# Three normalisations and the gate tables go from VectorE to ScalarE in a fused two-layer recurrence with mixture FFNs

**Profile.** How to read it: one execution, slowest core, us unless ns; L and a number is a source line. 1 busy time by engine, 2 the same in 40 slices (tenths; PEclk the granted TensorE clock), 3 DMA queues, 4 the chain that set the end, 5 groups by cost and what they waited for, 6 DMA issues and landing times.

```text
span 967.0 us, 35373 instructions
## 1 busy us (share of the span) xinstructions
PE 913.1 (94%) x11796; PEld 757.3 (78%) x11796; DVE 815.7 (84%) x5130; ACT 463.5 (48%) x2786; POOL 233.5 (24%) x582
## 2 busy tenths in 40 slices
PE   5699999999999999999999999999999999999987
PEld 4577788888788888888888888887888788887777
DVE  4767788899999989998999999998999898877654
ACT  4233444455555555555555555555555554443333
POOL 2512021323232232313141413232231312110110
PEclk9899999999999999999999999999999999999999
DMA  8000000000000000000000000000000000000000
GB/s 243 6 2 4 3 4 3 5 2 2 8 3 8 3 8 3 7 3 8 3 8 2 5 5 3 8 2 8 3 7 3 5 2 5 2 6 2 5 1 7
DMA packets 12294, 10.15 MB, mean 11 GB/s; under 512 B 2032, under 2 KB 11088, under 8 KB 12112
## 3 DMA queue, kind: packets, MB, share of 16 engines
q1 hardware_dynamic: 12112, 7.89, 2.8%
HBM read 6.84 MB, written 1.05 MB: 8 GB/s over the span
## 4 chain that ended last, share of the span: by engine, by line
PE 74%; DVE 13%; issue 6%; ACT 4%; DMA 2%; SPq 1%; POOL 0%; DVEq 0%
PE gu L967 29%; PE zb L1013 22%; PE dn L989 20%; DVE hist L846 7%; ACT feed L639 3%; DMA out<-acc_b 1%; DVE feed L877 1%; DVE hidden L806 1%; DVE w_lo L797 1%; PE zb L898 1%; PE zb L904 1%; DVE acc_b L824 1%; PE zb L917 1%; ACT silu L645 1%; DVE acc_a L824 1%
## 5 line engine op out<-in xcount | busy, mean ns | idle before, releaser
L639 ACT ACTIVATE feed<-zb 128x4 f32<-128x4 f32 x2048 | 286.1, 177 | 445.5 <-PE zb L1013 441.7
L967 PE MATMUL gu<-xs,w_hi 128*128 128x256 f16 (+3 forms) x2160 | 422.6, 268 | 19.2 <-DVE hidden L806 6.8
L846 DVE TENSOR_TENSOR_SCAN hist<-coef,feed 128x24 f16<-128x24 f32 x2048 | 326.0, 197 | 68.2 <-ACT feed L639 35.1
L1013 PEld LDWEIGHTS zb<-hist,wh_hi 128*128 128x128 f16 x4096 | 256.3, 96 | 150.0 <-DVE hist L846 106.9
L989 PE MATMUL dn<-wd,hidden 128*128 128x128 f32 (+1 forms) x2028 | 367.3, 283 | 0.1
L1013 PE MATMUL zb<-hist,wh_hi 128*128 128x2 f16 x4096 | 340.7, 170 | 24.2 <-DVE hist L846 12.0
L989 PEld LDWEIGHTS dn<-wd,hidden 128*128 128x128 f32 (+1 forms) x2028 | 287.9, 192 | 5.2 <-DVE hidden L806 0.3
L967 PE MATMUL gu<-xs,w_lo 128*128 128x256 f16 (+3 forms) x1080 | 287.5, 269 | 0.0
L1013 PE MATMUL zb<-hist,wh_lo 128*128 128x2 f16 x2048 | 271.5, 164 | 0.0
L806 DVE SCALAR_TENSOR_TENSOR hidden<-gu,silu 128x128 f32<-128x128 f32 (+1 forms) x864 | 237.0, 274 | 28.2 <-ACT silu L645 27.4
L877 DVE TENSOR_TENSOR feed<-hist 128x16 f32<-128x16 f16 (+1 forms) x1099 | 196.0, 178 | 35.7 <-DVE hist L846 1.4
(11 more groups left out here) (125 smaller groups left out, 537.0 us busy)
## 6 DMA issues: line engine op xcount, KB each, us to landing
w<-expert_gate SPq DMA_DIRECT2D x4, 352.0 KB, 6.3
w<-expert_up SPq DMA_DIRECT2D x4, 352.0 KB, 7.0
x<-x SPq DMA_DIRECT2D x32, 32.0 KB, 2.1
wd<-expert_down SPq DMA_DIRECT2D x4, 256.0 KB, 6.4
out<-acc_b SPq DMA_DIRECT2D x32, 32.0 KB, 1.8
wd<-expert_down SPq DMA_DIRECT2D x2, 192.0 KB, 7.3
wi<-w_in SPq DMA_DIRECT2D x1, 256.0 KB, 7.0
w<-shared_gate SPq DMA_DIRECT2D x1, 176.0 KB, 2.4
```

The costliest lines, as they stand in the source:

```text
L639: act.activation(c_slots, z.unsqueeze(2).to_broadcast([P, SEQS, 2]), ACT.Tanh, scale=1.0 / Z_SCALE).then_inc(c_ready[l], 1)
L846: dve.tensor_tensor_scan(out=hist[:, place(g, l):place(g, l) + STATE], data0=at_step(coef[l][d % 2], t), data1=feed[g % 2][:, l].rearrange ...
L967: mm = pe.matmul(dst, part[g][:, r], src[:, low, c], start=(g == 0 and p == 0), stop=(p == last), skip_group_check=True)
L1013: mm = pe.matmul(z, wh16[w][:, l, :], hist[:, place(g - 1, l) + slot:place(g - 1, l) + STATE:SLOTS], start=False, stop=(n == 2), skip_grou ...
```

**Timings so far.**

| what | value |
|---|---|
| time, median of 3 runs | 970.38 us (969.02 to 971.27) |
| the profiled execution | 968.74 us, span 967.0 us |
| TensorE (PE) busy | 913.1 us, 94% |
| VectorE (DVE) busy | 815.7 us, 84% |
| ScalarE (ACT) busy | 463.5 us, 48% |
| GpSimd (POOL) busy | 233.5 us, 24% |
| mean granted TensorE clock | 0.996 |
| chain that ended last | PE 74%, DVE 13%, issue 6%, ACT 4%, DMA 2% |

**Computes.**

```python
x = x + 0.5 * ffn(layernorm(x))
x = x + attn(layernorm(x))
x = x + 0.5 * ffn(layernorm(x))

def layer(x, g, b, W_in, b_in, W_h, b_h, W_out, b_out):     # attn: two of these
    x_n = (x - mean) * rsqrt(var + 1e-5) * g + b
    u, v = split(x_n @ W_in.T + b_in)
    def step(h, u_t, v_t):
        gate = sigmoid(u_t)
        cand = tanh(v_t + h @ W_h.T + b_h)
        h = gate * cand + (1 - gate) * h
        return h, h @ W_out.T + b_out
    return x + ys
```

**Change tried.** The layer 2 normalisation (`xn[1]`) and the two FFN normalisations (`fn_a`, `fn_b`) become ScalarE activations with a scale of 1/std and a bias of -mean/std; GpSimd computes that bias in one more small instruction for each. The four writes of a tile's gate tables (two for each layer, `coef`) become ScalarE activations, with the guard against a zero gate as a factor on tanh in place of a maximum. All stay at the same half-slots. VectorE's reciprocals of the gates, and TensorE's transposes, wait on ScalarE's semaphore in place of VectorE's.

```diff
-GATE_FLOOR = -1.0 + 2.0 ** -24
+GATE_GUARD = 1.0 - 2.0 ** -23
...
+            def shift_by(win, stg, name, d, suffix=""):
+                pool.wait_ge(stg.sem["pool"], stg.past(win, "pool", "rstd" + suffix, d))
+                pool.tensor_scalar(sh[name][:], mv[name][:, 0:1], rs[name][:, 0:1], -1.0, ALU.mult, ALU.mult)\
+                    .then_inc(stg.sem["pool"], 1)
...
                 if k == at["rstd"]:
                     rstd(win, stg, "f" + h, d, "moments")
+                    shift_by(win, stg, "f" + h, d)
...
                 if k == at["rstd_y"]:
                     rstd(win, in2, "y1", d, "moments_y", "_y")
+                    shift_by(win, in2, "y1", d, "_y")
...
+                if l == 1 and k == at["normed"]:
+                    act.wait_ge(stg.sem["pool"], stg.past(win, "pool", "shift", d))
+                    act.activation(xn[1][:], y1[:], ACT.Identity, scale=rs["y1"][:, 0:1], bias=sh["y1"][:, 0:1])\
+                       .then_inc(stg.sem["act"], 1)
...
+                for n in range(2):
+                    if k == at[f"gate{n}"]:
+                        part = slice(n * TOK // 2, (n + 1) * TOK // 2)
+                        act.wait_ge(stg.sem["act"], stg.past(win, "act", "gate_tanh", d))
+                        act.activation(coef[l][q][:, part, GATE::GATE_STEP],
+                                       u_tanh[l][:, part].unsqueeze(2).to_broadcast([P, TOK // 2, 2]),
+                                       ACT.Copy, scale=GATE_GUARD, bias=1.0).then_inc(stg.sem["act"], 1)
...
+                if k == at["normed"]:
+                    src = (x0 if h == "a" else x2)[win.parity(d)]
+                    act.wait_ge(stg.sem["pool"], stg.past(win, "pool", "shift", d))
+                    act.activation(fn[h][:], src[:], ACT.Identity, scale=rs["f" + h][:, 0:1], bias=sh["f" + h][:, 0:1])\
+                       .then_inc(stg.sem["act"], 1)
...
-                for n in range(2):
-                    if k == at[f"gate{n}"]:
-                        part = slice(n * TOK // 2, (n + 1) * TOK // 2)
-                        dve.wait_ge(stg.sem["act"], stg.past(win, "act", "gate_tanh", d))
-                        dve.tensor_scalar(coef[l][q][:, part, GATE::GATE_STEP],
-                                          u_tanh[l][:, part].unsqueeze(2).to_broadcast([P, TOK // 2, 2]),
-                                          GATE_FLOOR, 1.0, ALU.max, ALU.add).then_inc(stg.sem["dve"], 1)
...
-                        dve.wait_ge(stg.sem["dve"], stg.past(win, "dve", f"gate{2 * n // PIECES}", d))
+                        dve.wait_ge(stg.sem["act"], stg.past(win, "act", f"gate{2 * n // PIECES}", d))
...
-                if k == at["normed"]:
-                    dve.wait_ge(in2.sem["pool"], in2.past(win, "pool", "rstd_y", d))
-                    normalise(xn[1], y1, "y1").then_inc(in2.sem["dve"], 1)
...
-                if k == at["normed"]:
-                    dve.wait_ge(stg.sem["pool"], stg.past(win, "pool", "rstd", d))
-                    normalise(fn[h], src, name).then_inc(stg.sem["dve"], 1)
...
-                    pe.wait_ge(stg.sem["dve"], stg.past(win, "dve", "normed", d))
+                    pe.wait_ge(stg.sem["act"], stg.past(win, "act", "normed", d))
                     pe.transpose(bank[:, 3 * TOK:4 * TOK], fn[h][:], ident[:]).then_inc(stg.sem["pe"], 1)
```

More of the change, by code:

```diff
@@ L98 @@
 IN1 = dict(
-    dve=["stats_x", "moments_x", "y", "gate0", "gate1", *(f"inverse{n}" for n in range(PIECES))],
+    dve=["stats_x", "moments_x", "y", *(f"inverse{n}" for n in range(PIECES))],
     pool=["eps_x", "rstd_x", "var_y", "eps_y", "rstd_y", "biased", "saved"],
     pe=["turned", "projected"],
-    act=["normed", "affine", "gate_tanh"])
+    act=["normed", "affine", "gate_tanh", "gate0", "gate1"])
 IN2 = dict(
-    dve=["y", "stats_y", "moments_y", "normed", "gate0", "inverse0", "gate1",
-         *(f"inverse{n}" for n in range(1, PIECES))],
-    pool=["biased", "eps_y", "rstd_y"],
+    dve=["y", "stats_y", "moments_y", *(f"inverse{n}" for n in range(PIECES))],
+    pool=["biased", "eps_y", "rstd_y", "shift"],
     pe=["read_out", "turned", "projected"],
-    act=["affine", "gate_tanh"])
+    act=["normed", "affine", "gate_tanh", "gate0", "gate1"])
 JOIN = dict(dve=["x"], pool=[], pe=["read_out"], act=[])
 FFN_IN = dict(
-    dve=["stats", "moments", "normed", "top_logit", "total", "inv_total", "top_probs",
+    dve=["stats", "moments", "top_logit", "total", "inv_total", "top_probs",
          "top_index", "inv_pair"],
-    pool=["eps", "rstd", "shifted", "exps", "probs", "pair", "guarded", "weights", "index_f",
+    pool=["eps", "rstd", "shift", "shifted", "exps", "probs", "pair", "guarded", "weights", "index_f",
           "first", "second", "mix"],
     pe=["turned", "logits"],
-    act=["high", "full", "logits_copied"])
+    act=["normed", "high", "full", "logits_copied"])
 class Window:
@@ L221, in macaron @@
         rs = {s: sb(f"rs_{s}", [TOK, 1]) for s in ("x", "y0", "y1", "fa", "fb")}
+        sh = {s: sb(f"sh_{s}", [TOK, 1]) for s in ("y1", "fa", "fb")}
         fn = {h: sb(f"fn_{h}", [TOK, P]) for h in "ab"}
@@ L387, in window @@
                     sp.wait_ge(acc_done["a"], win.count(FFNS, 0, 1))
-                    sp.wait_ge(ffn_in["a"].sem["dve"], ffn_in["a"].past(win, "dve", "normed", d - 1))
+                    sp.wait_ge(ffn_in["a"].sem["act"], ffn_in["a"].past(win, "act", "normed", d - 1))
                     for s in range(SEQS):
@@ L839, in window @@
                             if t == 0:
-                                dve.wait_ge(stg.sem["dve"], stg.past(Window(d), "dve", "gate0", 0))
+                                dve.wait_ge(stg.sem["act"], stg.past(Window(d), "act", "gate0", 0))
                             if t % (STEPS // PIECES) == 0:
@@ L892, in project @@
                         pe.wait_ge(ffn_in["a"].sem["act"], ffn_in["a"].past(win, "act", "logits_copied", d + 1))
-                    by = "act" if l == 0 else "dve"
-                    pe.wait_ge(stg.sem[by], stg.past(win, by, "normed", d))
+                    pe.wait_ge(stg.sem["act"], stg.past(win, "act", "normed", d))
                     pe.transpose(bank[:, 3 * TOK:4 * TOK], xn[l][:], ident[:]).then_inc(stg.sem["pe"], 1)
```

**Predicted.** Where the change acts, a chain of 74% TensorE and 13% VectorE was taken to set the time. 970.4 - 2.9 + 0.5 + 0.45 gave 968.4 us; up to 1 us from smaller delays gave 967.5 us, range 963.5 to 971.5.

**Outcome.** The edit hardly moved the run time (-0.38%).

The changed kernel takes 966.78 us (median of 8 runs, 965.6 to 967.99) against 970.68 us before (8 runs beside it, 967.84 to 972.68): a ratio of 0.9962, with a 95% interval of 0.9947 to 0.9978. That is 3.9 us, or 0.4%, faster. The profiled execution took 967.07 us, span 965.3 us, against 968.74 us and 967.0 us before; it happens to be only 1.7 us shorter than the one before, so what follows goes by where in the span the two differ and not by the two spans alone. Their mean granted TensorE clocks differ too, which bears on the start.

The account below looks back on a forecast made before the run.

Parts of the forecast that it names:

- The slot that the prediction named: Half-slot 84, first FFN's normalisation on VectorE: removing it gives back about 0.18 us, 16 times, 2.9 us.
- smaller delays of VectorE: Multiplies by VectorE elsewhere: smaller delays to them may give 1 us more, taking 968.4 to 967.5 us.
- A gain in proportion to the work moved: Experiments' rival, whole kernel: every microsecond off VectorE helps in proportion; 6.0 of 33.5 us returned costs 0.7 us; no chance given.
- Most moved work: Gate writes, layer 2 and second FFN normalisations: expected off the path, in slots set by the loop or by TensorE.
- ScalarE's pieces: Moved work on ScalarE: 0.40 to 0.45 us per normalisation, about 0.3 us per gate write; nearly everything fits its holes.
- Its 0.5 us for what does not fit: ScalarE's holes of 0.5 to 0.56 us, and 0.25 us behind the layer 2 tanh: 0.5 us allowed as lost.
- The threatened 5 us from pushed tanhs: A ScalarE piece pushes the loop's tanh 0.1 us in three slots per window: 5 us, 973 us; slower had chance 0.13.
- The start: Before the first transpose: GpSimd's additional instruction and the longer activation stand in the open, 0.45 us.

**Why the prediction was right, and where its terms were off.**

The forecast was 967.5 us, faster, with a range of 963.5 to 971.5 us. Measured were 966.78 us against 970.68 us before, and again 967.04 us against 970.3 us beside it. The slot that the prediction named is real, and it is about half of the gain. Its other terms were off in both directions, so that the sum came out near is in part luck.

**The main cause: one slot of the window, where VectorE's list was longer than the loop.** The prediction said that of the 33.5 us taken from VectorE only the first FFN's normalisation, at half-slot 84, lay on the path. The distance from scan to scan there fell from 0.99 to 0.80 us. Its median over ten windows is 0.98 to 0.99 us in both traces with that normalisation on VectorE and 0.80 to 0.81 us in all six with it on ScalarE. With it alone put back on VectorE the kernel took 969.73 us against 969.36 us before the change (ratio 1.0011, 0.9999 to 1.0023): the whole gain was gone, with 27.5 us of VectorE's work still moved.

**The slot's term was too large.** The prediction had 0.18 us come back 16 times, 2.9 us. It comes back 11 times: two of the 16 normalisations run ahead of the recurrence, and in the first three windows VectorE had time to spare in this slot (0.75, 0.85 and 0.80 us before, the same within 0.01 us after). Over all passes the slot gave 2.05 us, about half of the 3.9 us. With this normalisation alone moved, the time from the first to the last scan fell by 1.9 us; the kernel took 968.12 us against 969.36 us (ratio 0.999, 0.9979 to 1.0002), a gain that is not clear of no change.

**The rest of the gain needs all parts of the change, and its mechanism is open.** The prediction allowed 1 us for smaller delays of VectorE. From the first to the last scan the changed kernel is 3.5 us shorter than the one before (875.12 to 871.62 us), 4.3 us in its repetition, 4.5 us with the first two tiles on VectorE: 1.5 to 2.5 us beyond the slot. With the gate writes back on VectorE it was 2.3 us, with the layer 2 and second FFN normalisations back 2.2 us, about what the slot alone gives; with the first FFN's normalisation back and all else moved it was 0.5 us. The timed runs agree: 968.4 and 968.35 us against 969.36 us before (ratios 0.9987 and 0.999, where the whole change, timed beside other runs of the kernel before, has 0.9962), so each of these parts put back costs 2.4 to 2.7 us, although the half-slots where it stands do not get longer. Part of the rest shows as pauses of about 0.3 us: the slots that exceed their median by over 0.12 us add up, over 12 windows, to 10.1 us before and 8.1, 8.2 and 7.5 us in the changed kernel, its repetition and the one with the first two tiles on VectorE. Why these are fewer or shorter there is not shown; that a less loaded VectorE makes a pause up again is a reading that no run tested. A gain in proportion to the work moved is not what was seen: putting the 6.0 us of the first FFN's normalisation back would have cost 0.7 us by it, and cost 4.7 us by the ratios.

**Most moved work gave nothing in its own slot.** The gate writes and the two other normalisations sat in slots bounded by TensorE or by the loop itself. With the gate writes back on VectorE, or the two normalisations, no place in the window differed from the changed kernel by more than 0.025 us in the median, but for half-slots 50 and 52, which trade 0.05 us where the gate writes go back.

**ScalarE's pieces were longer than said, and no slot paid for it.** The prediction had 0.40 to 0.45 us for a normalisation and about 0.3 us for a gate write; they take 0.48 to 0.49 us and 0.43 us. It had taken a one-operand sibling of 400 ns as its measure, while the new ones have two per-partition operands. Its 0.5 us for what does not fit came to nothing net: behind the layer 2 tanh the loop's tanh is held up by 0.05 us, and the next slot, bounded by TensorE, is shorter by as much. The threatened 5 us from pushed tanhs did not come.

**The start.** The prediction allowed 0.45 us for GpSimd's extra instruction and the longer activation in the open. The first transpose did move from 5.51 to 6.03 us, by 0.52 us. In the traces the first scan comes 1.7 us later (56.91 to 58.60 us), but that is not shown to be a cost of the change. ScalarE's 2.40 us wait for GpSimd there is not the reason: with VectorE doing the first two tiles the wait was gone, the first scan came at 59.69 us and the kernel took 967.11 us, no less than the changed one beside it (967.04 us). The late starts go with a granted clock of 0.50 to 0.79 between 32 and 40 us, the early ones with 0.95 and 0.98. And the executions of one kernel differ in this: the mean granted clock of an execution was 0.996 in the profile before and 0.993 in the one after, but 0.993 in the median of the timed runs of both kernels. Runs of the kernel before at 0.991 to 0.993 took 970.4 us, those at 0.996 or more 967.6 us. Why the clock falls there in some executions stays open.

So the two profiled executions differ by +1.7 us in the start, -2.0 us in half-slot 84, -1.5 us in the rest of the recurrence and +0.1 us behind the last scan, or by -1.7 us in all. The timed runs, whose clocks have the same median, differ by 3.9 us (interval 2.1 to 5.1 us), which is near what the recurrence alone lost (3.5 and 4.3 us).

**What to carry to other kernels.**

In a loop whose period is set by a recurrence, an engine that is 84% busy can be short of time in single slots: compare the distance between two passes of the loop with its floor, slot by slot and window by window, and count only the windows in which the slot is really too long (11 and not 16 here). Such a slot is where to look first, but it need not be the whole gain: here 6.0 of the 33.5 us moved stood in it and gave 2.0 us, the other 27.5 us gave nothing without it, and yet with either part of them put back 2.4 to 2.7 us were lost. Size the instruction on the new engine by one of the same operands. Before a difference between two traces is put down to the change, hold the granted clock of the two executions against that of the timed runs.

**What the runs showed of the hardware that was not expected.**

- A 128x128 gate write that steps over its tile took 430 ns on ScalarE and 271 ns on VectorE; an activation of that size with a scale and a bias from per-partition operands took 483 ns, with a scale alone 400 ns.
- Slots about 0.3 us longer than their like stand in all eight traces, mostly about 14 us (17 or 18 slots) or twice that apart and at no fixed place in the window; in one of them VectorE stands idle for 0.31 us, put down to "issue". 30 to 40 such slots cost 7.5 to 10.3 us over 12 windows.
- The granted clock of the stretch from 32 to 40 us, ahead of the recurrence, was 0.95 and 0.98 in two traces and 0.50 to 0.79 in six, and the first scan of those six came 1.7 to 3.7 us later than before the change. Executions of the unchanged kernel at a mean granted clock of 0.991 to 0.993 took 970.4 us in the median, those at 0.996 to 0.998 took 967.6 us.
